# Row picking in a product-key attention kernel: three wide VectorE operations become sixteen short ones

## The diff under test

For each pick k, one operation compares the 54 positions with the position picked, multiplies by the 54 candidate rows and accumulates the sum into one column. `after(c)` now waits for the last of the sixteen.

```diff
-                shape = [P, TOPK, NC]
-                c = mark(V.tensor_tensor(pick[:, :, :], iota[:, :].unsqueeze(1).to_broadcast(shape),
-                                         pos[:, :].unsqueeze(2).to_broadcast(shape), ALU.is_equal))
-                after(c)
-                c = mark(V.tensor_tensor(pick[:, :, :], pick[:, :, :],
-                                         cand[:, 1, :].unsqueeze(1).to_broadcast(shape), ALU.mult))
-                after(c)
-                c = mark(V.tensor_reduce(row_f[:, :], pick[:, :, :], AX.X, ALU.add))
+                for k in range(TOPK):
+                    c = mark(V.scalar_tensor_tensor(pick[:, k, :], iota[:, :], pos[:, k:k + 1], cand[:, 1, :],
+                                                    ALU.is_equal, ALU.mult, accum_out=row_f[:, k:k + 1]))
                 after(c)
                 V.tensor_copy(row_i[:, par, t, :], row_f[:, :]).then_inc(row_ready, 1)
```

## The program it belongs to

```python
q = (x @ Wq_pk).reshape(b, n, P, HEADS, DIM_KEY).transpose(2, 0, 1, 3, 4)
sim = jnp.einsum('pbnhd,pkhd->pbnhk', q, pk_keys)
scores, idx = jax.lax.top_k(sim, PK_TOPK)              # 16 of 128, in each half
index = (idx0[..., :, None] + idx1[..., None, :])      # 16 x 16 pairs
score = (scores[0][..., :, None] + scores[1][..., None, :])
final_scores, pk_idx = jax.lax.top_k(score, FINAL_TOPK)     # 16 of the pairs
final_indices = jnp.take_along_axis(index, pk_idx, axis=-1)
...
k = jnp.einsum('bnhk,bnhkd->bnhd', softmax(final_scores), keys_table[ind])
v = jnp.einsum('bnhk,bnhkd->bnhd', softmax(final_scores), values_table[ind])
```

## Where the time went without the edit

| | |
|---|---|
| median of 3 runs | 10705.25 us (10703.8 to 10724.94) |
| span of the profiled execution | 10704.9 us |
| GpSimd (POOL) busy | 8057.5 us (75%), 8202 instructions |
| TensorE matmul (PE) busy | 7510.4 us (70%) |
| VectorE (DVE) busy | 5506.8 us (51%), 23698 instructions |
| ScalarE (ACT) busy | 4098.3 us (38%) |
| chain of waits, by engine | POOL 67%, issue 22%, PE 6%, DVE 2% |
| DMA moved | 103 GB/s over the span |

### Profiler output for the unedited kernel

How to read it: one execution, slowest core, us unless ns; L and a number is a source line. 1 busy time by engine, 2 the same in 40 slices (tenths; PEclk the granted TensorE clock), 3 DMA queues, 4 the chain that set the end, 5 groups by cost and what they waited for, 6 DMA issues and landing times.

```text
span 10704.9 us, 113170 instructions
## 1 busy us (share of the span) xinstructions
PE 7510.4 (70%) x29040; PEld 5732.6 (54%) x29040; DVE 5506.8 (51%) x23698; ACT 4098.3 (38%) x12195; POOL 8057.5 (75%) x8202
## 2 busy tenths in 40 slices
PE   6776767677676776767767677676766767667666
PEld 4555555555555555555555455455555555555444
DVE  5555554555545555455554555545554555555543
ACT  3433433344343433433334334333433334334322
POOL 3777777777777777777777777777777777777777
PEclk7888888888888888888888888888888888888878
DMA  2333333333333333333333333333333333333333
GB/s 76 102 103 109 103 108 103 103 107 103 108 103 108 101 102 109 103 109 103 102 109 103 109 103 102 108 103 108 103 102 108 103 107 102 103 108 104 103 103 98
DMA packets 421129, 1111.26 MB, mean 104 GB/s; under 512 B 132627, under 2 KB 149523, under 8 KB 420116
## 3 DMA queue, kind: packets, MB, share of 16 engines
q0 software_dynamic: 393216, 1074.27, 35.2%
q1 hardware_dynamic: 27284, 29.64, 0.9%
HBM read 1099.19 MB, written 4.19 MB: 103 GB/s over the span
## 4 chain that ended last, share of the span: by engine, by line
POOL 67%; issue 22%; PE 6%; DVE 2%; ACT 1%; DMA 1%; POOLq 1%; SPq 0%; DVEq 0%; ACTq 0%
POOL rows L289 67%; PE bank L422 3%; DMA rows<-table,row_i 1%; PE bank L435 1%; PE bank L400 0%; ACT diag L619 0%; POOLq L286 0%; PE bank L368 0%; ACT L610 0%; PE bank L339 0%; ACT prob L632 0%; DVE yb L965 0%; PE bank L358 0%; PE bank L438 0%; DVE nrow L949 0%
## 5 line engine op out<-in xcount | busy, mean ns | idle before, releaser
L289 POOL DMA_INDIRECT rows<-table,row_i x8192 | 8056.2, 983 | 2629.3 <-issue 2613.2
L422 PE MATMUL bank<-rows,diag 128*128 128x256 f32 x16384 | 4647.1, 450 | 2067.9 <-DMA rows<-table,row_i 1965.3
L422 PEld LDWEIGHTS bank<-rows,diag 128*128 128x128 f32 x16384 | 3750.4, 232 | 2937.2 <-issue 2079.6
L619 ACT ACTIVATE diag<-ident,wgt 128x128 f32<-128x128 f32 x8192 | 2441.5, 389 | 3.4 <-DVE wgt L943 3.4
L625 ACT ACTIVATE kv<-bank 128x256 f32<-128x256 f32 x512 | 196.1, 383 | 4995.2 <-PE bank L422 4995.2
L883 DVE MAX8 half<-bank 128x8 f32<-128x128 f32 x1024 | 254.0, 289 | 2518.2 <-PE bank L410 2506.7
L435 PE MATMUL bank<-kT,qT 128*128 128x128 f32 (+3 forms) x1024 | 443.2, 520 | 170.7 <-DVE kT L961 170.7
L929 DVE TENSOR_TENSOR pick<-iota,pos 128x864 f32<-128x864 f32 x512 | 542.5, 1060 | 17.6
L932 DVE TENSOR_TENSOR pick<-pick,cand 128x864 f32<-128x864 f32 x512 | 542.2, 1059 | 17.8
L935 DVE TENSOR_REDUCE row_f<-pick 128x16 f32<-128x864 f32 x512 | 539.1, 1053 | 17.8
L632 ACT ACTIVATE prob<-bank,nrow 128x128 f32<-128x128 f32 (+3 forms) x512 | 270.1, 527 | 665.1 <-DVE nrow L949 665.1
(11 more groups left out here) (130 smaller groups left out, 7880.6 us busy)
## 6 DMA issues: line engine op xcount, KB each, us to landing
rows<-table,row_i POOLq DMA_INDIRECT x8192, 2.8
adj_sb<-adjT SPq DMA_DIRECT2D x16, 1024.0 KB
xb<-x_in SPq DMA_DIRECT2D x16, 256.0 KB, 2.9
out<-yb SPq DMA_DIRECT2D x15, 256.0 KB, 3.0
w_sb<-w SPq DMA_DIRECT2D x2, 1024.0 KB
rows<-wpkT SPq DMA_DIRECT2D x1, 512.0 KB
rows<-keysT SPq DMA_DIRECT2D x1, 512.0 KB
wq_sb<-wq SPq DMA_DIRECT2D x1, 512.0 KB
```

What stands on the lines that cost most here:

```text
L289: pool.indirect_dma_start(rows[:, GROUP * ring + k, :], None, table, bass.IndirectOffsetOnAxis(ap=row_i[:, par, t, GROUP * g + k:GROUP * g ...
L422: last = mm(kv_ps[:, 0:2 * D], diag[:, t % 2, k, :], rows[:, slot, :], start=(k == 0), stop=(k == TOPK - 1))
L619: last = A(diag[:, t % 2, k, :], ident[:, :], ACT.Copy, scale=wgt[:, par, t, k:k + 1])
```

## Forecast, written ahead of the run

The prediction took GpSimd's fetches, busy plus fixed idle time, to bound the kernel: 10705 less 303 us of excess is 10402, plus 40 us for remaining delays gives 10442 us, 8 in 10 between 10400 and 10580.

## Measured

Faster: a run takes 2.5% less time than it did.

The changed kernel takes 10444.94 us (median of 4 runs, 10443.54 to 10447.73); the kernel before took 10707.27 us beside it. The ratio is 0.9754, with a 95% interval from 0.9741 to 0.9768: faster by 262.3 us. The span of the profiled execution is 10443.0 us (before 10704.9).

What follows compares the result with a forecast made beforehand.

Steps and rivals of the forecast that it cites:

- GpSimd sets the end and VectorE counts only through it: Whole kernel: GpSimd's fetches, busy 8056.2 us and idle 2629.3 us, make the span; VectorE's time counts only through its effect on them.
- Nearly all of the 303 us of excess fetch time: GpSimd's fetches at L289: 864-element two-input VectorE operations cause nearly all of 303 us excess, 0.59 us per unit.
- The sixteen cost 0.15 to 0.25 us each: VectorE's sixteen new 54-element operations: 0.15 to 0.25 us each, 2.4 to 4 us per unit, so its load hardly changes.
- The sixteen will not hold a fetch: Fetches meeting the sixteen 54-element operations: expected not to be held up, since L760 does not hold up the fetch meeting it.
- each for at most its own length: Fetches meeting the sixteen short operations: the fallback claim, each operation holds a fetch up no longer than it lasts itself.
- the alternative that the prediction named: Fetches meeting the sixteen: each waits about 0.1 us, two to three per unit, giving near 10550 us; no separate chance given.
- 40 us stay for L755 and short collisions: Fetch delays remaining after the change: 40 us left for L755 and its like and short collisions, added to 10402 us.
- The way to slower: The sixteen, without a gap, keep fetches out until the last ends: 2.6 us waiting per unit, about 11730 us; slower 0.07.

## Looking back

### Why the prediction was right

**The main cause, and the number that shows it.** GpSimd issues 8192 fetches (indirect DMAs of 128 table rows each) one after the other and sets the end, and VectorE's two 864-element operations with both inputs in SBUF (the compare and the multiply) kept fetches waiting until they ended, 262.0 us in all. With the same two operations, as wide as ever, reading one input from PSUM, the kernel took 10428.81 us against 10705.94 before beside it. The reduction behind them, as wide and as long but with one input, held nothing in the trace of before: 474 fetches had their read, 130 ns after their start, while it ran, and none lost more than 4 ns. Reading one input from PSUM leaves the operations whole; the changed kernel, which took 10444.94 us against 10707.27, gained because it cut them into sixteen short ones that let a fetch in between, not because VectorE had less to do: its busy time rose from 5506.8 to 5563.3 us.

**GpSimd sets the end and VectorE counts only through it.** Right. The fetches' busy time fell by 261.4 us and the kernel by 262.3. It also held where the time went the other way: with compare and multiply in 32 plain pieces, fetches were busy 459.0 us longer and the kernel took 457.8 us more. With memsets between the pieces VectorE was busy for 6806.8 us, 1300 more than before, and the kernel took 10429.31 us.

**Nearly all of the 303 us of excess fetch time comes from the wide two-input operations.** Right: of the 308.4 us by which the delayed fetches exceeded the median of 946 ns, 262.0 end with them. Another 28.5 belong to the operation on 2048 elements that masks the adjacency matrix (L755), which has one SBUF input: a second input is not the only thing that holds a fetch.

**The sixteen cost 0.15 to 0.25 us each and leave VectorE's load as it was.** Right: one every 0.196 us, some 3.2 us a unit.

**The sixteen will not hold a fetch, as the four operations of 512 elements of the same kind (L760) don't; or each for at most its own length.** The first half was a wrong reading, the second held as a bound. Operations of this kind do hold fetches. The trace of before has it in another line, in this stretch of its timeline:

```profile
2680.53 0.68 DVE L819 SCALAR_TENSOR_TENSOR xb<-ex,xn 128x512 f32<-128x512 f32 x1
2680.61 1.42 POOL L289 DMA_INDIRECT rows<-table,row_i  x1 [0.30 <-issue]
```

This fetch lost 0.48 us to a lone operation of that kind and 512 elements. L760 looked harmless because of when the fetches came: a fetch let go at L755's end comes back every 1.25 us, and two of L760's operations take about as long (0.60 to 0.65 us apart), so 30 of the 33 reads that met it came about 0.13 us after the recorded start of one, when the one before had ended, and passed. In the changed kernel 14 fetches came to L760 about 0.1 us earlier, and each lost some 50 ns until the operation in flight ended. What was true of the sixteen is the bound: of some 1350 fetches whose read fell among them, 368 were delayed by 30 ns or more and lost 15.5 us in all, 53 ns each at most. So the alternative that the prediction named, 0.1 us for each of two to three fetches a unit and a time near 10550, did not come either: 2.6 a unit met the sixteen, but most lost less than 30 ns.

**40 us stay for L755 and short collisions.** About right: the surplus that is left is 47.5 us, 15.5 of it behind the sixteen and 18.9 behind L755. So 10442 was forecast and 10444.94 measured.

**The way to slower: sixteen without a gap keep a fetch out until the last ends.** It did not happen here, but it is a real mechanism. Plain compare and multiply pieces of the same 54 elements, one every 125 ns, kept most fetches that came after the first 0.8 us of sixteen out until the last ended, and the kernel took 11163.75 us; a one-column memset after each piece brought 10429.31 us. In the changed kernel the fused operations come every 196 ns, with a read-out of the accumulator between, and let fetches in. Which of their traits does it, the spacing, the read-out or the kind of operation, is not told apart. The accumulation is not needed: without it, and with the wide reduction back, they came every 185 ns and the kernel took 10473.26 us, with a memset in the read-out's place 10450.57 us. I had no row for this difference between two kinds of short operations, and the forecast was lucky in it.

The fetch reads its row numbers from SBUF, so one rule bears on all this: the Trainium skill's page "SBUF — State Buffer", section "Who interferes with whom", states that a VectorE instruction with two SBUF inputs contends with a GpSimd instruction that reads SBUF. The same page of the Trainium skill, section "Summary: rules for kernel authors", adds that of such a pair the one that issues second fully blocks until the first finishes. The run with one input in PSUM agrees with the first part (fetch mean 949 ns, before 983). The second part holds for the single wide operations, where the delays ended with them (all 396 whose read came 0.24 to 0.88 us into the compare); behind plain pieces 125 ns apart it falls short, since fetches waited there up to 1.27 us, over some ten pieces.

### What to carry to other kernels

When an engine that is not on the critical path runs beside the one that is, look at the mean against the median of the critical engine's operation: 983 against 946 ns over 8192 operations was 303 us, of which the change got back 262. Then ask which operation ends where the delay ends, and whether it can read one input from PSUM, or be cut into pieces with an operation between that has no two SBUF inputs (a one-column memset here); cutting alone may make it worse, as the 32 plain pieces did (11163.75 us). Delays that a trace puts down to single lines are not savings: freeing the compare alone, which held 231.6 us, gained 67.6 us (10638.34 against 10705.94), as the next operation took over.

### What the runs showed of the hardware that was not expected

- Two-input pieces of 54 elements 125 ns apart, each recorded as lasting 210 ns, let fetches in during the first 0.8 us of sixteen and then kept them out: all whose read came 1.1 to 2.0 us into the compare's pieces waited, nearly all of them to the end of the last. The same pieces 136 ns apart with a memset between kept none out for more than 45 ns.
- A wide operation holds a fetch only in part of its recorded time: of the compare's 1.06 us before the change, the first 0.16 us let all 39 fetches pass that came then, and all 396 that came between 0.24 and 0.88 us waited to its end.
- It works the other way round too. Of the 1015 multiply pieces (with memsets between) in which a fetch came to its read, 1009 took longer, about 237 ns for 205, and none of the others did: there, it seems, VectorE waited for the fetch.
- A compare-and-multiply with a per-partition number as one operand came every 185 ns, where a plain two-input operation of 54 elements came every 125; the accumulator's read-out, 80 ns long in the records, added only 11 ns.
- Some operations with one SBUF input hold a fetch as well. Before the change L755 (2048 elements in 1.22 us, 0.6 ns each) delayed all 30 fetches whose read met it, by up to 1.02 us, and the copy in L875 (512 elements in 0.43 us, 0.8 ns each) 15 of 16. The reduction in L935 (864 elements in 1.05 us, 1.2 ns each) delayed none of 474. The ones that hold took less time per element; whether that is the reason no run tests. Three rows of the timeline before, the fetch passing the reduction:

```profile
5284.84 0.95 POOL L289 DMA_INDIRECT rows<-table,row_i  x1 [0.30 <-PE bank L422]
5284.84 1.05 DVE L935 TENSOR_REDUCE row_f<-pick 128x16 f32<-128x864 f32 x1
...
5286.01 1.22 DVE L755 TENSOR_SCALAR neg<-adj_sb 128x2048 f32<-128x2048 int32 x1
```
